# A transposed copy of the attention input moved from on-chip memory to HBM, and the score buffers widened from six to eight

## The diff under test

The tile `xt` is gone. For images 1 to 3 ScalarE copies each turned chunk of 512 tokens into one of the two buffers of `xc`, SyncE's queue stores it to a new HBM tensor `x1t` (24 stores of 256 KB), and each of the 16 normalisations of an image loads its chunk from there again (48 loads of 256 KB). ScalarE's scaled rounding and VectorE's scaling read that buffer, VectorE in place and after ScalarE. Image 0 has no trip through HBM: its chunks stay in the not yet used part of `turned`, so the second and third pair of transposes wait for its normalisations. A raw chunk waits for an earlier store and its statistics. The memory of `xt` goes to `pr`, which has eight buffers where it had six.

```diff
--- before.py
+++ after.py
@@ -567,7 +567,7 @@
         return named + [(self.bob, row(io["L2_conv_b_out"], 0, 128)), (self.ident, io["ident"])]
 
 
-def layer1(nc, io, x1, x2, A):
+def layer1(nc, io, x1, x1t, x2, A):
     with ExitStack() as ctx:
         P = Stage(nc, ctx, "l1")
         SC = float(C) ** -0.5
@@ -585,8 +585,7 @@
         bob = P.sb("bob", [128, 128])
         grp = P.sb("grp", [128, 128])
         zero = P.sb("zero", [128, 1])
-        pr = P.sb("pr", [128, 6, 2, 1024])
-        xt = P.sb("xt", [128, TOK])
+        pr = P.sb("pr", [128, 8, 2, 1024])
         qh, ql = P.sb("qh", [128, TOK], F32R), P.sb("ql", [128, TOK], F32R)
         kh, kl = P.sb("kh", [128, TOK], F32R), P.sb("kl", [128, TOK], F32R)
         vh, vl = P.sb("vh", [128, 32, 128], F16), P.sb("vl", [128, 32, 128], F16)
@@ -605,7 +604,7 @@
         psF = P.ps("F", [128, 512])
 
 
-        ident_in, x_first, weights, xc_in = P.sem("ident_in"), P.slots("x_first", 4), P.sem("weights"), P.slots("xc_in", 2)
+        ident_in, x_first, weights, xc_in, xt_out = P.sem("ident_in"), P.slots("x_first", 4), P.sem("weights"), P.slots("xc_in", 2), P.slots("xt_out", 2)
         xs_in, y_out = P.slots("xs_in", 2), P.slots("y_out", 2)
 
         S_full, pv_done, F_full, bounded = P.sem("S_full"), P.sem("pv_done"), P.sem("F_full"), P.sem("bounded")
@@ -647,6 +646,7 @@
         first = [("channels", 0, ch) for ch in range(8)] + [("moments", 0, k) for k in range(3)]
 
 
+        first_x = f32(turned[:, 1:3].rearrange("p a b c d e -> p (a b c d e)"))
         first_raw = pr[:, 0:2].rearrange("p a b c -> p (a b c)")
 
         def on_vector(m, q):
@@ -685,10 +685,14 @@
                 bank(*job)
                 if b:
                     xc_back[xc_use["raw", b, *a][0]] = ("turned", S_use[job][0] + 1)
+                    i = buffer(*job)
+                    xc_back[i] = ("stored", 8 * b + a[0])
             elif what == "moments" and a[0]:
                 bank(*job)
             elif what == "norm":
-                buffer(*job)
+                i = buffer(*job)
+                x_in[i] += 1 if b else 0
+                xc_use[job] += (16 * x_in[i],)
             elif what == "normal":
                 count["lo"] += 1
                 xc_back[xc_use["norm", b, *a][0]] = ("split", count["lo"])
@@ -715,10 +719,21 @@
                     for name in (("k", "q") if a[2] == 0 else ("v",)):
                         splits[name, a[0], a[1]] = len(splits)
 
+        xt_use, n_xt = {}, [0, 0]
+        for b in range(1, NI):
+            for ch in range(8):
+                i = xc_use["channels", b, ch][0]
+                n_xt[i] += 1
+                xt_use[b, ch] = (i, 16 * n_xt[i])
+
         def S_wait(w, *use):
             _, i, turn = S_use[use]
             if turn:
                 w.wait_ge(S_free[i], turn)
+
+        def xt_wait(w, b, ch):
+            i, stored = xt_use[b, ch]
+            w.wait_ge(xt_out[i], stored)
 
         def xc_wait(w, *use):
             back = xc_use[use][1]
@@ -727,8 +742,11 @@
             what, n = back
             if what == "turned":
                 w.wait_ge(S_full, n)
+            elif what == "split":
+                w.wait_ge(lo_done, n)
             else:
-                w.wait_ge(lo_done, n)
+                w.wait_ge(stats, n + 1)
+                xt_wait(w, *divmod(n, 8))
 
         def sync(e):
             w = Waits(e)
@@ -737,6 +755,12 @@
                 e.dma_start(first_raw[:, 1024 * k:1024 * k + 1024].rearrange("p (t c) -> p t c", c=128),
                             x1[0, 16 * k:16 * k + 16].rearrange("(t r) c d -> (r c) t d", r=2)).then_inc(x_first[k], 16)
 
+            def store_channels(b, ch):
+                i = xc_use["channels", b, ch][0]
+                _, bk, turn = S_use["channels", b, ch]
+                w.wait_ge(S_free[bk], turn + 1)
+                e.dma_start(x1t[b, :, 512 * ch:512 * ch + 512], xc[:, i]).then_inc(xt_out[i], 16)
+
             def ahead():
                 w.wait_ge(lo_done, len(normals))
                 for dst, src in A.sources(io):
@@ -745,6 +769,8 @@
             def turn(m, half):
                 if m >= 3:
                     w.wait_ge(pv_done, 4 * (m - 3) + 4)
+                elif m:
+                    w.wait_ge(lo_done, normals[0, 4 * m - 1, 1] + 1)
                 if half == 0:
                     w.wait_ge(p_hi, 2 * m + 2)
                 else:
@@ -762,6 +788,13 @@
                         xc_wait(w, *job)
                         e.dma_start(xc[:, i].rearrange("p (t c) -> p t c", c=128),
                                     x1[b, 8 * a[0]:8 * a[0] + 8].rearrange("(t r) c d -> (r c) t d", r=2)).then_inc(xc_in[i], 16)
+                    elif what == "channels":
+                        store_channels(b, a[0])
+                    elif what == "norm" and b:
+                        i = xc_use[job][0]
+                        xc_wait(w, *job)
+                        xt_wait(w, b, a[0])
+                        e.dma_start(xc[:, i], x1t[b, :, 512 * a[0]:512 * a[0] + 512]).then_inc(xc_in[i], 16)
                 if 0 <= step < STEPS and step % 16 == 15:
                     G = step // 16
                     for q in range(2):
@@ -893,8 +926,9 @@
                 u, bk, _ = S_use["channels", b, ch]
                 w.wait_ge(S_full, u + 1)
                 if b:
-                    w.wait_ge(lo_done, normals[b - 1, ch, 1] + 1)
-                e.activation(xt[:, 512 * ch:512 * ch + 512], psS[:, bk, :], ACT.Copy).then_inc(S_free[bk], 1)
+                    xc_wait(w, "channels", b, ch)
+                o = xc[:, xc_use["channels", b, ch][0]] if b else first_x[:, 512 * ch:512 * ch + 512]
+                e.activation(o, psS[:, bk, :], ACT.Copy).then_inc(S_free[bk], 1)
 
             def root(b):
                 g = gs[:, b % 2]
@@ -902,12 +936,15 @@
                 e.activation(g[:, 12:13], g[:, 11:12], ACT.Sqrt).then_inc(rooted, 1)
 
             def normal(b, ch, kind):
+                i, _, ready = xc_use["norm", b, ch, kind]
                 z, g = normals[b, ch, kind], gs[:, b % 2]
+                if b:
+                    w.wait_ge(xc_in[i], ready)
                 w.wait_ge(moments, 8 * b + 8)
                 if z >= 2:
                     before = [p for p, k in normals.items() if k == z - 2][0]
                     w.wait_ge(S_full, S_use["v" if before[2] else "q", before[0], before[1]][0] + 1)
-                e.activation(nh[:, z % 2, :], xt[:, 512 * ch:512 * ch + 512], ACT.Identity, bias=g[:, 8:9], scale=g[:, 7:8]).then_inc(split_hi, 1)
+                e.activation(nh[:, z % 2, :], xc[:, i] if b else first_x[:, 512 * ch:512 * ch + 512], ACT.Identity, bias=g[:, 8:9], scale=g[:, 7:8]).then_inc(split_hi, 1)
 
             def product(b, ch, kind):
                 sl = slice(512 * ch, 512 * ch + 512)
@@ -946,7 +983,7 @@
                         product(*a)
                 m, r = divmod(step + 11, 4)
                 if 0 <= m < GROUPS:
-                    q, unit = r % 2, pr[:, m % 6, r % 2, :]
+                    q, unit = r % 2, pr[:, m % 8, r % 2, :]
                     if r < 2:
                         s = st[:, m // 4 % 4, q]
                         w.wait_ge(maxed, 2 * (m // 4) + 2)
@@ -969,7 +1006,7 @@
             def channels(b, ch):
                 _, bk, turn = S_use["channels", b, ch]
                 w.wait_ge(S_free[bk], turn + 1)
-                e.bn_stats(bn[:, ch, :], xt[:, 512 * ch:512 * ch + 512]).then_inc(stats, 1)
+                e.bn_stats(bn[:, ch, :], xc[:, xc_use["channels", b, ch][0]] if b else first_x[:, 512 * ch:512 * ch + 512]).then_inc(stats, 1)
 
             def fold(b, k):
                 g, m = gs[:, b % 2], 8 * b
@@ -1003,9 +1040,12 @@
             def normal(b, ch, kind):
                 i = xc_use["norm", b, ch, kind][0]
                 g = gs[:, b % 2]
-                w.wait_ge(moments, 8 * b + 8)
-                xc_wait(w, "norm", b, ch, kind)
-                e.tensor_scalar(xc[:, i], xt[:, 512 * ch:512 * ch + 512], g[:, 7:8], g[:, 8:9], ALU.mult, ALU.add).then_inc(affine, 1)
+                if b:
+                    w.wait_ge(split_hi, normals[b, ch, kind] + 1)
+                else:
+                    w.wait_ge(moments, 8)
+                    xc_wait(w, "norm", b, ch, kind)
+                e.tensor_scalar(xc[:, i], xc[:, i] if b else first_x[:, 512 * ch:512 * ch + 512], g[:, 7:8], g[:, 8:9], ALU.mult, ALU.add).then_inc(affine, 1)
 
             def product(b, ch, kind):
                 sl = slice(512 * ch, 512 * ch + 512)
@@ -1062,9 +1102,9 @@
                     s = st[:, pair % 4]
                     u, bk, turn = S_use["s", U]
                     w.wait_ge(S_full, u + 1)
-                    if m >= 6:
-                        low_halves(w, m - 6, q)
-                    e.tensor_tensor_reduce(pr[:, m % 6, q, 512 * (kc % 2):512 * (kc % 2) + 512], psS[:, bk, :], zero[:].broadcast_to([128, 512]), 1.0, -3.0e38,
+                    if m >= 8:
```

(9 more changed lines are left out.)

## The computation

```python
def _L1_conv_ref(x, gn_scale, gn_bias, wq, bq, wk, bk, wv, bv, wo, bo):
    B, H, W, C = x.shape            # 4, 64, 64, 128
    N = H * W
    h = group_norm(x, gn_scale, gn_bias)      # 32 groups, mean and variance over the image
    hf = h.reshape(B, N, C)
    q = hf @ wq + bq
    k = hf @ wk + bk
    v = hf @ wv + bv
    w_ = jnp.einsum('bqd,bkd->bqk', q, k) * C ** (-0.5)
    w_ = jax.nn.softmax(w_, axis=2)
    o = jnp.einsum('bqk,bkd->bqd', w_, v)
    o = o @ wo + bo
    return x + o.reshape(B, H, W, C)
```

## The kernel as it stood

| what | value |
|---|---|
| time, median of 3 (lowest to highest) | 3626.66 us (3626.36 to 3626.80) |
| profiled execution: its own time, its span | 3626.66 us, 3624.9 us |
| granted TensorE clock, mean | 0.927 |
| busy share: PE, DVE, ACT, POOL | 88%, 75%, 71%, 60% |
| busy share of DMA queue q1 (SyncE and others) | 69.0% |
| HBM read, written | 192.87 MB, 113.25 MB |

### One profiled run, no edit

One profiled execution on the slowest core, in us unless ns is written; L12 is line 12 of the kernel. 1 busy time (PEld: TensorE's weight loads), 2 busy tenths in 40 slices (PEclk: granted clock), 3 DMA queues, 4 the chain that ended last, 5 costly groups with the idle time before them and its releaser, 6 DMA issues. The chain is left out here.

```text
span 3624.9 us, 62929 instructions
## 1 busy us (share of the span) xinstructions
PE 3198.8 (88%) x20462; PEld 2235.0 (62%) x20462; DVE 2733.5 (75%) x6692; ACT 2560.0 (71%) x4733; POOL 2191.8 (60%) x2044
## 2 busy tenths in 40 slices
PE   6999998699998999899998999978898857888898
PEld 5777776476666666676666766656676633333348
DVE  5899997566666666666666656559699979998889
ACT  4788886477787777777777767759676557776764
POOL 5789886255565555565555556544013458887885
PEclk7999999799999999999999999989899966878789
DMA  8777774199996999889996999962344455666569
GB/s 217 199 203 204 193 203 122 26 178 188 191 186 124 188 194 189 149 152 193 194 191 126 180 179 188 191 151 92 118 177 168 159 168 170 196 186 200 173 191 278
DMA packets 1345974, 631.91 MB, mean 174 GB/s; under 512 B 1107568, under 2 KB 1225968, under 8 KB 1344880
## 3 DMA queue, kind: packets, MB, share of 16 engines
q1 hardware_dynamic: 1314880, 560.23, 69.0%
q0 software_dynamic: 29184, 67.27, 7.0%
q10 hardware_dynamic: 1584, 0.40, 0.1%
HBM read 192.87 MB, written 113.25 MB: 84 GB/s over the span
## 5 line engine op out<-in xcount | busy, mean ns | idle before, releaser
L1106 POOL TENSOR_TENSOR l_halves<-l_pr,l_halves 128x1024 f16<-128x1024 f32 x384 | 841.8, 2205 | 590.6 <-ACT l_halves L958 590.6
L1067 DVE CUSTOM_DVE_ANT_0 l_pr<-l_S,l_zero 128x512 f32<-128x512 f32 x1024 | 674.8, 686 | 258.4 <-PE l_S L790 255.0
L958 ACT ACTIVATE l_halves<-l_pr 128x1024 f16<-128x1024 f32 x512 | 515.7, 1049 | 349.6 <-DMA l_turned<-l_halves 349.6
L873 PE MATMUL l_O<-l_turned,l_vh 128*128 128x256 f16 x2048 | 573.1, 280 | 71.0 <-DMA l_turned<-l_halves 70.0
L953 ACT ACTIVATE l_pr<-l_pr,l_st 128x1024 f32<-128x1024 f32 x512 | 581.5, 1137 | 8.6 <-DVE l_st L1073 8.6
L874 PE MATMUL l_O<-l_turned,l_vl 128*128 128x256 f16 x2048 | 562.4, 275 | 0.0
L875 PE MATMUL l_O<-l_turned,l_vh 128*128 128x256 f16 x2048 | 562.0, 274 | 0.0
L788 PE MATMUL l_S<-l_kh,l_qh 128*128 128x512 f32 x1024 | 489.0, 477 | 2.8 <-DVE l_st L1067 2.7
L873 PEld LDWEIGHTS l_O<-l_turned,l_vh 128*128 128x128 f16 x2048 | 200.0, 98 | 379.5 <-issue 249.0
L790 PE MATMUL l_S<-l_kl,l_qh 128*128 128x512 f32 x1024 | 411.3, 402 | 0.0
L789 PE MATMUL l_S<-l_kh,l_ql 128*128 128x512 f32 x1024 | 410.2, 401 | 0.0
(11 more groups left out here) (282 smaller groups left out, 7847.7 us busy)
## 6 DMA issues: line engine op xcount, KB each, us to landing
l3b_u<-ub SPq DMA_DIRECT2D x256, 256.0 KB, 3.0
l_kq<-l_hl SPq DMA_DIRECT2D x192, 128.0 KB, 5.4
l_kq<-l_hl POOLq DMA_DIRECT2D x192, 128.0 KB, 4.4
zs<-l_tmp SPq DMA_DIRECT2D x64, 256.0 KB, 3.3
ub<-l3a_u SPq DMA_DIRECT2D x32, 512.0 KB, 3.4
l3b_z<-zs SPq DMA_DIRECT2D x64, 256.0 KB, 3.7
yz<-l3b_z SPq DMA_DIRECT2D x64, 256.0 KB, 3.3
l3b_dt<-yz SPq DMA_DIRECT2D x32, 512.0 KB, 5.3
```

What stands on the lines that cost most here:

```text
L873: e.matmul(out, vh[:, kt, :], hi, start=(j == 0 and k == 0), stop=False)
L958: e.activation(halves[:, m % 2, 0, q, :], unit, ACT.Copy).then_inc(p_hi, 1)
L1067: e.tensor_tensor_reduce(pr[:, m % 6, q, 512 * (kc % 2):512 * (kc % 2) + 512], psS[:, bk, :], zero[:].broadcast_to([128, 512]), 1.0, -3.0e ...
L1106: e.tensor_tensor(halves[:, m % 2, 1, r, :], pr[:, m % 6, r, :], halves[:, m % 2, 0, r, :], ALU.subtract).then_inc(p_lo_pool, 1)
```

## Timing with the edit

New time over old: 1.0062, so slower.

The kernel after takes 3651.33 us (median of 6, 3639.58 to 3656.95), the kernel before beside it 3626.51 us (median of 6, 3623.88 to 3631.00). The ratio is 1.0062, with a 95% interval of 1.0046 to 1.0079: 0.62% slower, between 17 and 29 us. The profiled execution took 3650.09 us, its span 3648.3 us.

What follows compares the result with a forecast made beforehand. Second layer bound by full DMA engines between images' starts, and by the chain of normalising, product and split around them; 12 + 14 - 2 = +24 us gives 3650 us, within 3622 to 3695.

Steps and rivals of the forecast that it cites:

- 12 us for the stores: Full DMA stretches between images' starts: 24 stores at 0.8 us make 19 us, of which 12 us are counted.
- 14 us for the loads: Chain around an image's start: 48 loads, each adding 0.3 us on the path through ScalarE, VectorE and GpSimd, 14 us.
- -2 us for the buffers: VectorE's writes into the score buffers: eight instead of six give back little, 2 us.
- A plain 256 KB transfer takes 0.8 us: From a stretch of large plain transfers, 0.33 MB per us: an estimated 0.8 us of all DMA engines each.
- ScalarE and TensorE wait for transposes in these stretches: Between the images' starts: DMA busy share 1.07, 3.0 us per transpose, and both engines wait for transposes.
- The strongest way to a faster kernel: Transfers and loads hide completely, two further buffers save some 5 us at each of three starts: 3612 us; chance faster 0.14.

## Looking back

### Why the prediction was right in its total, and wrong in how it is made up

The time was forecast as 3650 us and came out at 3651.33 us, 24.8 us above before. The sum had three terms, 12 us for the stores, 14 us for the loads and -2 us for the buffers. The total fits by luck, because two errors of 7 us each cancel.

**The main cause: stores in stretches in which the DMA engines are full.** The attention of one image runs in 16 pairs of query tiles, 16 steps each; the next image's chunks are stored in the first eleven and normalised in the last three. Between the images' starts the DMA engines had a busy share of 1.07 before the change, with 67 transposes of 512 KB in 200 us. A plain 256 KB transfer takes 0.8 us of them, as the prediction worked out from another layer's traffic, and it pushes every later transpose back by that. In the trace of the kernel after 18.6 of 24.0 us came in there, over the first thirteen pairs of images 0 to 2. With the 24 stores alone added to the kernel before the time rose by 0.59% (0.45% to 0.73%), with 96 stores by 2.14% (2.01% to 2.28%), in the trace 77.5 us or 0.81 us for each. This step of the prediction had the mechanism and the price right. Its size was off: of 19 us only 12 were counted, without a reason given. The measured term is 18.6 us, the full price of all 24 stores. That ScalarE and TensorE wait for transposes in these stretches, which the prediction said without showing the wait, holds: ScalarE's waits for them were 349.6 us in all before the change.

**For the most part not the queue.** The same 96 stores issued from ScalarE's queue cost 1.68% (1.50% to 1.87%) where SyncE's cost 2.14%. So three quarters to four fifths of the cost, 60 of 79 us by the medians, come whoever issues, and 12 (by the traces) to 19 us (by the medians) hang on the place in SyncE's queue. Alone in ScalarE's queue the packets of a store took 0.77 us of all DMA engines, which is the price again.

**The loads: the step that failed.** The prediction put 0.3 us on the path for each of 48 loads, 14 us, since ScalarE, VectorE and GpSimd now stand in line behind a load in the chain around an image's start. That chain did not get longer. In the last two pairs of an image, where thirteen of its sixteen loads fall, the three images together took 0.4 us more with the change, and 0.4 us less with the loads alone. The new place in line hardly held anyone up: VectorE's scaling waited for ScalarE's rounding six times in the whole layer, 7.2 us in all, of which 0.3 us fell into each image's last two pairs. A load landed in 3.1 us where a chunk of the chain took 6 us (81 us for the thirteen that fall there), and none of the loads there was waited for. The DMA share rose from 0.58 to 0.77 there without a price.

What the loads did cost, 7.1 us in the trace of the kernel after and 8.5 us with the loads alone (0.28% by the times, 0.14% to 0.43%), came in the pair before, where normalisation begins while the DMA engines are still full. Three loads of each image fall there, and nine at 0.8 us are 7.2 us: the same price as that of a store. That is worked out, not shown: no run moved these nine alone into the part with room. ScalarE's wait for the first load of an image (2.1 us at most) looks like the cause and doesn't suffice: with the first two loads issued eight steps earlier that wait was gone and the pairs still lost 7.1 us. Part of the loss is TensorE's clock. In this pair of the first image TensorE stood still for 2.94 us and then worked some 3.5 us at 1.2 GHz in place of 2.4 GHz; the granted clock over the pair was 0.94 where it had been 1.00, an estimated 1.8 us. How the 7 us divide between the DMA engines' time and the clock stays open.

**The buffers.** They were given 2 us, since none of VectorE's waits at the score buffers was for the low halves that free one. They are not worth much: with six buffers the kernel took 3652.93 us, beside a kernel with eight and two earlier loads at 3653.80 us. A gain of a few microseconds, the 2 us among them, is neither shown nor excluded. The strongest way to a faster kernel, transfers hidden completely and 5 us gained at each image's start, failed at its first condition.

So one price for a transfer, 0.8 us, times the number of transfers that fall where DMA is full, comes out near the loss: 24 stores and 9 loads are 26 us, and 24.0 us were lost in the trace. For the stores this is shown, for the loads it is an account that fits and leaves the clock out. What the prediction had to ask of each transfer was first where it falls, and then who waits for it.

### What to carry to other kernels

Before a tile is moved to HBM, look at the DMA share of the stretch in which each of its transfers will be issued, and not at the mean over the kernel: in this kernel a store in a full stretch (share 1.07) cost its whole engine time, 0.8 us, and thirteen loads in a stretch with room (share 0.58) cost next to nothing. A wait in the table of waits can be a symptom of the full engines; removing it by an earlier issue in the same full stretch gave nothing. Progress marks, one instruction that comes once in so many steps, tell in which phase the time went more sharply than times that scatter by 10 to 20 us. Look at the granted clock of that phase too: a pause of TensorE can cost more than its own length.

### What the runs showed of the hardware

A 512 KB DMA transpose of f16 between two on-chip tiles took at most 3.0 us of the full DMA engines (200 us / 67, with six loads of 256 KB and the small transfers among them), or at least some 175 GB/s, where plain 256 KB stores cost 0.81 us each, about 320 GB/s. Times of the kernel before scattered from 3610.01 to 3630.57 us over 17 runs of one comparison, more than its first three runs (3626.36 to 3626.80 us) let expect. After 2.94 us without work TensorE's granted clock fell to 0.50 for some 3 us, and a granted clock below 1.00 over the 14th pair came in every kernel with the loads (in one to three of its three images) and in none without. Issuing from ScalarE instead of SyncE saved about 0.12 us for each store by the traces ((77.5 - 65.6) / 96) and 0.20 us by the medians (19.0 / 96); SyncE's issue of one lasted 0.98 us (median) behind the transposes, ScalarE's 0.33 us.
